# Quarter-plane expansion with a second set of depthwise results, and iterations that overlap by eight ticks

**Profiler page.** The page is one execution under the profiler, slowest core; times in us unless marked ns, Lnnn a source line. Parts: engine busy times, 40 slices in busy tenths (PEclk is TensorE's granted clock), DMA queues, the critical chain, the costliest instruction groups (busy, mean ns, idle before and its releaser), DMA issues.

```text
span 12770.6 us, 200690 instructions
## 1 busy us (share of the span) xinstructions
PE 10381.5 (81%) x59590; PEld 8134.1 (64%) x59590; DVE 10462.8 (82%) x23247; ACT 5245.8 (41%) x9929; POOL 8169.2 (64%) x7204
## 2 busy tenths in 40 slices
PE   4788888888888888888888888888888888888740
PEld 1566666767666676766666666666767666677630
DVE  6688888988888898888889888888988888887542
ACT  2444444444444444444444444444444444444212
POOL 0076666667666666766666676666667666767750
PEclk7787777778778778887778888777878777778755
DMA  0154444455454445554444554444455444445569
GB/s 19 42 162 144 146 145 134 145 149 159 144 149 148 135 146 150 162 147 145 144 134 146 152 164 147 142 145 132 145 150 159 145 147 143 138 143 159 170 186 294
DMA packets 642153, 1869.61 MB, mean 146 GB/s; under 512 B 148072, under 2 KB 258160, under 8 KB 622583
## 3 DMA queue, kind: packets, MB, share of 16 engines
q0 software_dynamic: 460800, 1416.04, 37.9%
q1 hardware_dynamic: 180220, 439.85, 11.2%
HBM read 1573.36 MB, written 280.77 MB: 145 GB/s over the span
## 4 chain that ended last, share of the span: by engine, by line
PE 50%; DVE 22%; issue 9%; ACT 7%; DMA 6%; POOL 3%; SPq 2%; DVEq 0%; ACTq 0%; POOLq 0%
PE bank L766 15%; DVE sums L1119 10%; PE bank L786 10%; PE bank L624 6%; DVE gbuf L1251 6%; PE bank L613 5%; PE bank L778 4%; POOL gbuf L580 3%; DMA xb<-x_scratch 2%; DMA corner_scratch<-cort 2%; PE bank L654 2%; PE bank L673 2%; PE bank L756 1%; PE bank L690 1%; ACT hbuf L849 1%
## 5 line engine op out<-in xcount | busy, mean ns | idle before, releaser
L580 POOL DMA_INDIRECT gbuf<-corner_scratch,rowi x7200 | 8169.0, 1135 | 4188.0 <-issue 1970.4
L1251 DVE SCALAR_TENSOR_TENSOR gbuf<-gbuf,wts 128x192 f32<-128x192 f32 (+1 forms) x14400 | 4417.4, 361 | 575.3 <-DMA gbuf<-corner_scratch,rowi 545.7
L1119 DVE SCALAR_TENSOR_TENSOR sums<-hbuf,wdw,sums 128x784 f32<-128x784 f32 x3072 | 3173.0, 1033 | 66.0 <-issue 34.2
L786 PE MATMUL bank<-wd,samp 97*128 97x96 f32 x14400 | 2256.9, 326 | 19.8 <-ACT zc L1012 19.8
L786 PEld LDWEIGHTS bank<-wd,samp 97*128 97x128 f32 x14400 | 2205.6, 242 | 40.6 <-ACT samp L1001 32.5
L766 PE MATMUL bank<-wc,aux 102*128 102x164 f32 x14400 | 2188.7, 308 | 0.2 <-DMA aux<-freq_scratch 0.2
L766 PEld LDWEIGHTS bank<-wc,aux 102*128 102x128 f32 x14400 | 2108.4, 195 | 89.0 <-issue 19.1
L1001 ACT ACTIVATE samp<-bank 96x384 f32<-96x384 f32 x2400 | 1160.8, 484 | 1723.8 <-PE bank L778 1703.3
L613 PE MATMUL bank<-xb,w1t 96*128 96x392 f32 (+1 forms) x2240 | 1423.5, 729 | 436.8 <-ACT hbuf L849 399.1
L778 PE MATMUL bank<-ident,gbuf 128*96 128x128 f32 x7200 | 1469.9, 322 | 233.2 <-ACT samp L1001 168.5
L778 PEld LDWEIGHTS bank<-ident,gbuf 128*96 128x96 f32 x7200 | 937.4, 147 | 735.6 <-issue 586.1
(11 more groups left out here) (149 smaller groups left out, 9604.9 us busy)
## 6 DMA issues: line engine op xcount, KB each, us to landing
corner_scratch<-cort SPq DMA_DIRECT2D x416, 384.0 KB
gbuf<-corner_scratch,rowi POOLq DMA_INDIRECT x7200
gbuf<-z_scratch SPq DMA_DIRECT2D x32, 1200.0 KB, 12.8
xb<-in_x SPq DMA_DIRECT2D x32, 1176.0 KB
x_scratch<-xb SPq DMA_DIRECT2D x32, 1176.0 KB, 6.2
abuf<-sa_scratch SPq DMA_DIRECT2D x32, 1176.0 KB
xb<-x_scratch SPq DMA_DIRECT2D x32, 1176.0 KB, 16.5
out<-dwo SPq DMA_DIRECT2D x32, 1176.0 KB, 8.2
```

Source lines behind the costliest of these rows:

```text
L580: pool.indirect_dma_start(out=gbuf[:, k, 4 * a:4 * a + 4, :].rearrange("p a c -> p (a c)"), out_offset=None, in_=corner_d[sa.par], in_offs ...
L786: mm = pe.matmul(y_bank[:, 0:C], samp[:, k, tap, :], wd[:, tap, :], start=(tap == 0), stop=(tap == TAPS - 1))
L1119: dve.scalar_tensor_tensor(out=ends if tap == TAPS1 - 1 else acc, in0=hb[:, top:top + QUART, dx:dx + W], scalar=wdw[:, k, tap + 1:tap + 2] ...
L1251: ins = dve.scalar_tensor_tensor(out=to, in0=step, scalar=wts[:, sa.par, t, THIRD * th + a, axis:axis + 1], in1=to, op0=ALU.mult, op1=ALU.add)
```

**Timings so far.**

- three runs: 12744.6, 12787.22, 12799.67 us; median 12787.22 us
- profiled execution, its own time: 12773.24 us
- profiled execution, span: 12770.6 us
- TensorE (PE) busy: 10381.5 us, 81%
- VectorE (DVE) busy: 10462.8 us, 82%
- ScalarE (ACT) busy: 5245.8 us, 41%
- GpSimd (POOL) busy: 8169.2 us, 64%
- mean granted TensorE clock: 0.776 of full

**Task.**

```python
h = jnp.einsum('oc,bchw->bohw', w1, x)                  # 96 -> 576 channels
h = relu(_bn(h, g1, b1, m1, v1))
h = _dwconv3x3(h, wdw)                                  # depthwise 3x3
h = relu(_bn(h, gdw, bdw, mdw, vdw))
out = jnp.einsum('oc,bchw->bohw', w2, h)                # 576 -> 96
x = x + _bn(out, g2, b2, m2, v2)
...
mag = jnp.abs(jnp.fft.rfft2(x, norm='ortho'))
ca = sigmoid(...)      # channel gate: 7-tap filters of mag, pooled, two dense layers
sa = sigmoid(...)      # spatial gate: mean, l2 and resized mag over channels, small convolutions
y = x * ca * sa
freq_e = resize(jnp.abs(jnp.fft.rfft2(y, norm='ortho')).mean(1, keepdims=True), ...)
aux = jnp.concatenate([y, coord, freq_e], 1)
offset = _conv(aux, off_w, off_b, (1, 1))
gate = sigmoid(_conv(relu(_conv(aux, dg1_w, dg1_b, (1, 1))), dg2_w, dg2_b))
y_base = _conv(y, base_w, base_b, (1, 1))
sampled = _grid_sample_taps(y, px, py)                  # bilinear, 9 taps a pixel, at offset
y_def = jnp.einsum('bcthw,oct->bohw', sampled, def_w.reshape(c, c, 9)) + def_b
z = (1 - gate) * y_base + gate * y_def
zn = batch-normalised z (mean and variance over all 32 images) * bn_g + bn_b
return relu(zn + x)
```

**Patch.** The expansion goes by quarter planes of 14 rows: the units are (quarter, channel tile), where the half-width last tile still covers two quarters in its two partition halves. Three padded buffers of 16 rows replace two of 30, and `dwo` holds two quarters in turn, so the first tap of a quarter waits for the projection of the quarter two before it (of one before, for the half-width tile, whose result has one place). The depthwise work is one unbroken run of 144 steps over ticks 2 to 68 of an image's expansion. Rows that a quarter needs from above, and that the residual will have overwritten, are copied aside for three borders instead of one. The iteration has 75 ticks: the eight draining ticks of one image's sampling fall into the first ticks of the next iteration, and the attention begins eight ticks before the iteration that it belonged to. There is one more iteration at the end (36 instead of 35).

```diff
+def part_rows(q):
+
+    top = max(QUART * q - 1, 0)
+    return top, min(QUART * q + QUART + 1, H) - top
...
-TICKS = N_TH + LAG_TURN
+TICKS = N_TH
 TAPS1 = TAPS - 1
 
 
-START = 73
-MIDDLE = 31
+AHEAD = 8
+START = 60
+MIDDLE = 28
...
+def attending(tick, at, old):
+
+
+    return (at, tick + AHEAD) if tick + AHEAD < TICKS else (old, tick + AHEAD - TICKS)
...
+def sampling(tick, lag, sa, last):
+
+
+    return (sa, tick - lag) if tick >= lag else (last, tick - lag + N_TH)
...
-PARTS = [1 if u % KT == KT - 1 else 2 for u in range(2 * KT)]
-PART0 = [sum(PARTS[:u]) for u in range(2 * KT + 1)]
+UNITS = [(2 * s + b, k) for s in range(2) for b in range(2) for k in range(KT) if k < KT - 1 or b == 0]
+N_U = len(UNITS)
+U_OF = {x: h for h, x in enumerate(UNITS)}
+LAST_OF = [max(U_OF[a, k] for a, k in UNITS if a == q or (a == q - q % 2 and k == KT - 1)) for q in range(4)]
+HB = 3
+TILES = [x for x in UNITS if x[1] < KT - 1]
...
-    other = [1.8 if LAG_DVE <= t < N_TH + LAG_DVE else 0.2 for t in range(TICKS + DVE_LAG)]
+    other = [1.8] * TICKS
...
+    weight = [1.0] * (N_U * TAPS1)
+    first, end = 2, TICKS - 6
...
+    span = [(START + age) % TICKS for age in range(first, end)]
+    level = (sum(weight) + sum(other[t] for t in span)) / len(span)
+    room = [max(level - other[t], 0.3) for t in span]
...
+    for h in range(N_U):
+        first = steps[TAPS1 * h]
+        for c in range(chunks(h)):
+            products.append((max(first - 2 - chunks(h) + c, 0) if h else c // 2, "unit", h, c))
+        products.append((max(first - 2, 1), "tap", h, 0))
+        products.append((steps[TAPS1 * h + TAPS1 - 1] + 1, "relu", h, 0))
+    for q in range(4):
+        for c in range(2):
+            products.append((steps[TAPS1 * LAST_OF[q] + TAPS1 - 1] + 2 + c, "project", q, c))
...
-        def padded(u):
-
-            s, k = divmod(u, KT)
-            return (hbuf[:, (4 * s + k) % 2, :, :], HALF) if k < 4 else (hlast[:, :, :], QUART)
...
-        def dwtile(k):
-            n = HALF * W if k < 4 else QUART * W
-            return dwo[:, k * HALF * W:k * HALF * W + n]
+        def padded(h):
+
+            k = UNITS[h][1]
+            return hbuf[:, TILES.index(UNITS[h]) % HB, :, :] if k < 4 else hlast[:, :, :]
+
+        def dwtile(q, k):
+            n = QUART * W
+            at = (4 * (q % 2) + k) * n if k < 4 else 8 * n
+            return dwo[:, at:at + n]
...
-                iteration(*(Img(None, k) if 0 <= k < N else None for k in (i + 2, i + 1, i, i - 1)))
+                iteration(*(Img(None, k) if 0 <= k < N else None for k in (i + 2, i + 1, i, i - 1, i - 2)))
...
                 for p in range(2):
-                    iteration(Img(m, 3 + p), Img(m, 2 + p), Img(m, 1 + p), Img(m, p))
-            for i in range(N - 3, N + 1):
+                    iteration(Img(m, 3 + p), Img(m, 2 + p), Img(m, 1 + p), Img(m, p), Img(m, p - 1))
+            for i in range(N - 3, N + 2):
                 single(i)
...
                 if name == "unit":
-                    s, k = divmod(u, KT)
+                    q, k = UNITS[u]
...
+                    if k < 4:
+                        r, rows = part_rows(q)
+                        r, rows = (r, 8) if c == 0 else (r + 8, rows - 8)
...
-                    if s == 1 and c == 0:
-
-                        wait(pe, s_edge, ex.at(1, 1))
-                        pe.matmul(bank[:, 0:W], w1, xedge[:, :], start=True, stop=True)
...
+                    if q > 0 and c == 0:
+
+                        pe.wait_ge(s_edge, ex.at(1, 1))
+                        pe.matmul(bank[:, 0:W], w1, xedge[:, q - 1, :], start=True, stop=True)
+                        mm = pe.matmul(bank[:, W:rows * W], w1, xb[:, ex.par, (r + 1) * W:(r + rows) * W], start=True, stop=True)
...
-                    wait(pe, s_relu, ex.at(2 * KT, KT * (u + 1)))
+                    pe.wait_ge(s_relu, ex.at(N_U, LAST_OF[u] + 1))
...
-                            lhs, rhs = w2t[:, k, :], dwtile(k)[:, c * CH * W:(c + 1) * CH * W]
+                            lhs, rhs = w2t[:, k, :], dwtile(u, k)[:, c * CH * W:(c + 1) * CH * W]
...
-                s, k = divmod(u, KT)
-                r, rows = chunk_rows(s, c)
+                q, k = UNITS[u]
                 if k < 4:
-                    v = 4 * s + k
+                    r, rows = part_rows(q)
...
-                        user = v - 2 if v >= 2 else v + 6
-                        wait(act, s_dw, ex.at(N_DW, TAPS1 * PART0[KT * (user // 4) + user % 4 + 1] - (N_DW if v < 2 else 0)))
-                    act.activation(hbuf[:, v % 2, r - HALF * s + 1:r - HALF * s + 1 + rows, 1:57],
+                        v = TILES.index((q, k)) - HB
+                        before = TAPS1 * (U_OF[TILES[v]] + 1) - (N_DW if v < 0 else 0)
+                        wait(act, s_dw, ex.at(N_DW, before))
...
-                s, k = divmod(u, KT)
-
-                wait(act, s_l0ev, ex.at(N_L0, L0_USE["unit", u, 3] + 1))
-                wait(act, s_pad, ex.at(6, (1, 2, 2, 2, 3, 4, 5, 5, 5, 6)[u]))
-
-                wait(act, s_l0mm, ex.at(N_L0, L0_USE["project", 0, 3] + 1 if s else 0))
-                hb, rows = padded(u)
-                act.activation(dwtile(k).rearrange("p (r w) -> p r w", w=W), hb[:, 0:rows, 0:W], ACT.Copy,
+                q, k = UNITS[u]
+
+                act.wait_ge(s_l0ev, ex.at(N_L0, L0_USE["unit", u, chunks(u) - 1] + 1))
+                wait(act, s_pad, ex.at(N_PAD, PADS[u]))
+
+                free = q - 2 if k < 4 else q - 1
+                wait(act, s_l0mm, ex.at(N_L0, L0_USE["project", free, 1] + 1 if free >= 0 else 0))
+                act.activation(dwtile(q, k).rearrange("p (r w) -> p r w", w=W), padded(u)[:, 0:QUART, 0:W], ACT.Copy,
                                scale=wdw[:, k, 0:1]).then_inc(s_tap, 1)
...
+                dve.wait_ge(s_x, ex.at(16, 16))
                 wait(dve, s_l0mm, ex.at(N_L0, 0))
-                dve.tensor_copy(xedge[:, :], xb[:, ex.par, (HALF - 1) * W:HALF * W]).then_inc(s_edge, 1)
+                rows = xb[:, ex.par, :].rearrange("p (q r w) -> p q r w", q=4, w=W)
+                dve.tensor_copy(xedge[:, :, :], rows[:, 0:3, QUART - 1, :]).then_inc(s_edge, 1)
...
             def depthwise(ex, n):
-                half, tap = divmod(n, TAPS1)
-                u = max(v for v in range(2 * KT) if PART0[v] <= half)
-                k, part = u % KT, half - PART0[u]
+                u, tap = divmod(n, TAPS1)
+                q, k = UNITS[u]
...
+                hb = padded(u)
+                if tap == 0:
+
+                    if u in CLEARS:
+                        clear(ex, hbuf[:, CLEARS.index(u), QUART + 1, :], n)
+                    if u == U_OF[0, KT - 1] + 1:
+                        clear(ex, hlast[64:128, QUART + 1, :], n)
+                    dve.wait_ge(s_tap, ex.at(N_U, u + 1))
...
-                ends = dwpart(k, part).rearrange("p (r w) -> p r w", w=W)
-                dve.scalar_tensor_tensor(out=ends if tap == TAPS1 - 1 else acc, in0=hb[:, top:top + QUART, dx:dx + W],
+                ends = dwtile(q, k).rearrange("p (r w) -> p r w", w=W)
+                dve.scalar_tensor_tensor(out=ends if tap == TAPS1 - 1 else acc, in0=hb[:, dy:dy + QUART, dx:dx + W],
                                          scalar=wdw[:, k, tap + 1:tap + 2], in1=acc if tap else ends,
```

More of the change, by code:

```diff
@@ L188, in expand_schedule @@
-    weight = [1.0] * (PART0[KT] * TAPS1)
-    bounds = ((2, MIDDLE), (MIDDLE + 6, TICKS - 6))
+        other[(t - AHEAD + DVE_LAG) % TICKS] += {"rows_and_weights": 2.5, "corners": 0.4, "scale": 1.5, "cols0": 0.25, "cols1": 0.25, "pooled": 3.0}.get(name, 0)
+    weight = [1.0] * (N_U * TAPS1)
+    first, end = 2, TICKS - 6
     steps, products = [], []
[L191 to L211, removed]
+    span = [(START + age) % TICKS for age in range(first, end)]
@@ new lines, in expand_schedule @@
+    level = (sum(weight) + sum(other[t] for t in span)) / len(span)
+    room = [max(level - other[t], 0.3) for t in span]
+    scale = sum(weight) / sum(room)
+    t, left = 0, room[0] * scale
+    for w in weight:
+        while left < w / 2 and t < len(span) - 1:
+            t += 1
+            left += room[t] * scale
+        steps.append(first + t)
+        left -= w
+    for h in range(N_U):
[4 more added lines that the diff above has]
+        products.append((steps[TAPS1 * h + TAPS1 - 1] + 1, "relu", h, 0))
@@ L217 @@
 N_DW = len(DW_TICK)
+CLEARS = [U_OF[TILES[len(TILES) - 4 + b - HB]] + 1 for b in range(HB)]
+N_PAD = HB + 2 + HB
+PADS = []
+for _u, (_q, _k) in enumerate(UNITS):
+    if _k == KT - 1:
+        PADS.append(HB + 1 + (_q > 0))
+    else:
+        PADS.append(min(_k, HB - 1) + 1 if _q == 0 else HB + 2 + _k % HB + 1 if _q == 3 else 0)
 L0_USE = {x: n for n, x in enumerate(x[1:] for x in PRODUCTS if x[1] in ("unit", "project"))}
@@ L560, in _, with iteration @@
         def _(pool):
-            def iteration(new, old, at, sa):
+            def iteration(new, old, at, sa, last):
                 if sa is None:
@@ L640, in turn_rows @@
```

(80 more changed lines are left out.)

175 lines of the change are left out of this document (85 added, 90 removed).

**Outcome.** Change in run time: -2.7%.

The changed kernel took 12425.84 us (median of 4 runs, 12406.16 to 12445.87) beside 12765.91 us for the kernel before: a ratio of 0.9733, 95% interval 0.9699 to 0.9766. It is faster by 340 us; the forecast was 817 us. Its profiled execution has a span of 12416.8 us.

The account below looks back on a forecast made before the run. PE (325.2 us) and DVE (320.8 us) were taken to nearly fill a 377 us iteration; 321 + 5 + 26 gives 352 us, and 32 x 352 + 706 gives 11,970 us, between 11,620 and 12,450 us.

Parts of the forecast that it names:

- race of two engines: In one 377 us iteration PE is busy 325.2 us and DVE 320.8 us, so the two nearly fill it.
- 25 us shorter: Per iteration, 377 us to 352 us: DVE's idle time in three stretches shrinks from 30.2 to about 5 us.
- The strongest rival: 18 first taps at 2.5 us of DVE each: 45 us, 386 us an iteration, 13,058 us; slower had chance 0.09.
- some 36 saved: In the first-tap rival's sum, the us an iteration saved, set against 45 us of first-tap cost.
- the last projection: Moved under the dense convolution, where PE is busy 90 of 90 us; DVE, idle 10.2 us in 6510 to 6550, has slack.
- the 26 us that were to stay: DVE's idle time outside the three stretches, staying near 26 us through the PE-bound stage and 10.2 us of gather waits.
- the forecast 31 us: DVE's idle time in an iteration: about 5 us left in the three stretches plus 26 us elsewhere.
- VectorE's other waits: DVE's idle time outside the three stretches stays near 26 us, including 10.2 us of interpolation waiting for gathers.
- the forecast 352 us an iteration: One iteration after the change: 321 us of DVE work, 5 and 26 us of idle time; 32 such plus 706 us.

**Why the prediction was right in direction and wrong in size.**

The prediction read the kernel rightly as a race of two engines that nearly fill an iteration, TensorE with 325 and VectorE with 321 of 377 us, and it forecast that an iteration would become 25 us shorter by taking idle time from VectorE: 12,787 to 11,970 us. Measured were 12,766 to 12,426 us, 340 us in place of 817. The time lies inside the stated range, 11,620 to 12,450 us, but at its slow end, and it is the width of the range that holds it, not the sum.

**What was right.** Outside the 25 ticks that hold the dense convolution VectorE's idle time fell. These ticks took 268.5 us of an iteration before and 250.7 us after (means of 20 iterations), their idle time 39.5 and 24.8 us. The strongest rival, eighteen first taps that each cost VectorE 2.5 us, didn't come: in the whole run after, VectorE waited 13.8 us for them. (The sum of that rival took off "some 36 saved" where the forecast's own saving is 25 us; with 25 us it gives 397 and not 386 us an iteration.)

**The step that failed.** The prediction let the last projection go under the dense convolution, "where PE is busy 90 of 90 us at full clock and DVE has slack anyway", and counted that as free: it took the idle time there as part of the 26 us that were to stay, and put no price on the work that came to TensorE. It looked at the wrong engine. In these 25 ticks TensorE was busy 104.0 of 104.1 us; the change put three more of the eight projected chunks into them (14.6 us of projections an iteration in place of 3.7), TensorE's work there rose to 111.3 us, and the stage to 112.2 us. VectorE's work in it hardly changed (92.7 and 93.5 us), so its idle time there rose from 11.5 to 18.7 us. Of 17.8 us gained in the other ticks 8.1 us were given back. That is the main cause of the small gain, and the largest part of the 12.5 us by which VectorE's idle time an iteration, 43.5 us, exceeds the forecast 31 us.

**The other ticks gained less than forecast too.** Nearly all of the forecast 25 us lay outside the convolution's ticks; 17.8 us came. The sum has VectorE's other waits stay as they were, and they did not. Those for the gathers were to remain at some 10 us an iteration and nearly went: from 3000 to 10500 us, some 20 iterations, from 233.7 to 11.4 us. Those for results of the attention (corners, columns of the transforms, the map of the spatial gate) grew in the same stretch from 208.1 to 342.5 us. Why they grew was not tested.

**VectorE's slack under the convolution wasn't free either.** The eight ticks without depthwise steps at the end of the expansion now lie under the convolution. With that stretch made 16 ticks long, all of it under the convolution, VectorE's work there fell by 15.6 us, the stage by 2.9 us only, and the other ticks grew by 16.6 us; the kernel took 12,835 us, so the whole gain was lost. With the expansion begun at another tick, so that the stretch lies outside the convolution, it took 12,265 us. And with four of the convolution's nine taps left out, which takes work from TensorE alone, the stage fell from 112.2 to 103.0 us and the other ticks stayed at 251 us, in all 12,115 us: it was TensorE's work that made the stage 112.2 us long. An experiment that takes only the projections out of these ticks was not run; that they are what filled them is read from the two traces.

**The list of waits named the wrong culprit.** VectorE's longest wait in the changed kernel is that of the residuals for their chunk, 13 us an iteration. With the residuals one tick later this wait fell to a tenth and the time stayed (12,415 us): the mix and the corners waited in its stead.

**The base was a little off.** The one iteration that was read took 377 us; the mean of 20 is 372.7 us. So the forecast 352 us an iteration was to be a saving of 21 us from the mean, of which 9.7 us came.

**The two parts don't add.** With the quarter planes alone, in iterations of 83 ticks, the kernel took 13,021 us, 1.9% more than the kernel before; with the overlap of the iterations alone 12,803 us, 0.2% more; both together take 2.7% less. Each alone moves projections under the convolution (10.9 and 14.5 us of them in an iteration in place of 3.7; its 25 ticks last 111.4 and 111.7 us) and gains too little elsewhere (3.2 us lost, 6.5 us gained). The prediction treated them as one and could not see this.

The Trainium skill (Perfetto Trace Analysis, Optimization Strategy) says that a kernel can have several regimes with different most-contended engines, and that interleaving them can help. This trace agrees as far as the regimes go: TensorE fills the convolution's ticks (104.0 of 104.1 us), VectorE leads in the others (229.0 to TensorE's 215.8 us of 268.5).

**What to carry to other kernels.**

In this kernel, where in-order engines go through a schedule of ticks together, an iteration came out as a sum over stages: the convolution's ticks as long as TensorE's work in them (112.2 and 111.3 us), the others as long as VectorE's work and its waits (250.7 us, 225.9 of them work). Work that is moved was free only where its own engine had slack. So price it engine by engine in the stage that it comes to, together with the work of other engines that moves along with it. A stretch that spares one engine its idle time by giving another engine more work in a stage that it already fills gives time back there. And a long wait in a list is no price: delay the waiter by a tick, and see whether the time moves or only the wait's name.

**What the runs showed of the hardware.**

With four of the nine taps of the dense convolution left out, TensorE has 200 of 450 matmuls fewer in these ticks. At the 0.152 us of busy time that one took in the changed kernel (68.5 us for 450) that is 30.4 us; TensorE's busy time there fell by 18.6 us only, as the matmuls that stayed took longer. The 250 of the convolution took 0.179 us each, 6.7 us more in all, and the sampling's taps and transposes, the projections and the expansion's units together 4.4 us more. The granted clock was lower: 0.96 to 0.99 in the 20 windows of the changed kernel, 0.86 to 0.92 in those with five taps, a mix of full clock (2.4 GHz) and half clock (1.2 GHz). TensorE had pauses there now, busy 90.8 of 102.4 us in one window where it had been busy 110.2 of 111.0. So thinning the work of the engine that filled the stage gave part of the gain back as slower matmuls. How much of their lengthening is the clock's was not separated.
